# Expert tiles: rows fetched six tiles ahead and in front of the stores, weights four ahead, intermediate tiles in the scan's memory

## What was changed

Three things change in the experts' phase. The buffers for rows go from 4 to 9, and each row fetch is issued six tiles ahead, placed in front of the store in the queue, where it was two ahead and behind the store. The buffers for weights go from 4 to 5 and their fetches are four tiles ahead, not three. The tiles `act1` and `hid` are no longer allocated: they lie in the memory of `upto` and `cont`, which the routing's scan has used before.

```diff
--- before.py
+++ after.py
@@ -978,8 +978,8 @@
     NT = dram["tile_start"].shape[1]
     WIDE = dram["pair_w"].shape[1]
     HALF = P // 2
-    KEEP_X, KEEP_W, KEEP_Y = 4, 4, 3
-    AHEAD = 3
+    KEEP_X, KEEP_W, KEEP_Y = 9, 5, 3
+    AHEAD, EARLY = 4, 6
     QUARTER = NB // 4
     WHOLE = 1.5 * 2 ** 23
     with ExitStack() as ctx:
@@ -999,8 +999,8 @@
         xt = [m.sb(f"e_xt{u}", [P, 2, ROW]) for u in range(KEEP_X)]
         wt = [m.sb(f"e_wt{u}", [P, WIDE]) for u in range(KEEP_W)]
         xT = [m.sb(f"e_xT{u}", [P, TILE]) for u in range(2)]
-        act1 = [m.sb(f"e_act1{u}", [P, 3, TILE]) for u in range(2)]
-        hid = [m.sb(f"e_hid{u}", [P, 3, TILE]) for u in range(2)]
+        act1, hid = [[t[:].rearrange("p q b -> p (q b)")[:, u * 3 * TILE:(u + 1) * 3 * TILE].rearrange("p (c t) -> p c t", c=3)
+                      for u in range(2)] for t in (upto, cont)]
         yT = [m.sb(f"e_yT{u}", [P, TILE]) for u in range(2)]
         yw = [m.sb(f"e_yw{u}", [P, 2, 2, D]) for u in range(2)]
         ys = [m.sb(f"e_ys{u}", [P, 2, D]) for u in range(KEEP_Y)]
@@ -1046,13 +1046,13 @@
                     sp.dma_start(back_rows[i * TILE:(i + 1) * TILE, :].rearrange("(h p) c -> p h c", p=P),
                                  ys[i % KEEP_Y][:]).then_inc(stored[i % KEEP_Y], 16)
 
-                fetch(0)
-                fetch(1)
+                for i in range(EARLY):
+                    fetch(i)
                 for i in range(NT + 2):
+                    if there(i + EARLY):
+                        fetch(i + EARLY)
                     if there(i - 2):
                         store(i - 2)
-                    if there(i + 2):
-                        fetch(i + 2)
                 for u in range(KEEP_Y):
                     sp.wait_ge(stored[u], 16 * len(range(u, NT, KEEP_Y)))
 
@@ -1177,7 +1177,7 @@
                         if i >= 2:
                             act.wait_ge(wide_hid, i - 1)
                             act.wait_ge(tail_hid, i - 1)
-                        a1 = act1[i % 2][:].rearrange("p c t -> p (c t)")
+                        a1 = act1[i % 2].rearrange("p c t -> p (c t)")
                         nc.scalar.activation(a1[:, 0:2 * TILE], b1[:, 0, :], ACT.Silu).then_inc(wide_act, 1)
                         act.wait_ge(tail_made, i + 1)
                         nc.scalar.activation(a1[:, 2 * TILE:], b1[:, 1, 0:TILE], ACT.Silu).then_inc(tail_act, 1)
@@ -1278,7 +1278,7 @@
                         dve.wait_ge(wide_made, i + 1)
                         if i >= 2:
                             dve.wait_ge(y_made, i - 1)
-                        a1, hd = [t[i % 2][:].rearrange("p c t -> p (c t)") for t in (act1, hid)]
+                        a1, hd = [t[i % 2].rearrange("p c t -> p (c t)") for t in (act1, hid)]
                         nc.vector.tensor_tensor(hd[:, 0:2 * TILE], b3[:, 0, :], a1[:, 0:2 * TILE], ALU.mult)\
                             .then_inc(wide_hid, 1)
                         dve.wait_ge(tail_act, i + 1)
```

## The program it belongs to

```python
flat = _rmsnorm(x, ln2_w).reshape(-1, Cx)
probs = jax.nn.softmax(flat @ router_w.T, axis=-1)
tp, ti = jax.lax.top_k(probs, TOPK)                 # TOPK = 2 of NE = 8
tp = tp / (jnp.sum(tp, axis=-1, keepdims=True) + 1e-09)
weights = jnp.sum(tp[..., None] * jax.nn.one_hot(ti, NE, dtype=flat.dtype), axis=1)
out = jnp.zeros_like(flat)
for e in range(NE):
    hh = jax.nn.silu(flat @ w1[e].T) * (flat @ w3[e].T)   # hidden size 170
    out = out + weights[:, e:e + 1] * (hh @ w2[e].T)
return x + out.reshape(Bx, Tx, Cx)
```

## The kernel as it stood

| | us |
|---|---|
| time, median of 2 runs (lowest, highest) | 3142.4 (3122.49, 3162.31) |
| the profiled execution, its time | 3119.09 |
| its span | 3117.2 |
| PE busy over the span | 2259.6 (72%) |
| DVE busy | 1662.5 (53%) |
| GpSimd busy | 1582.6 (51%) |
| ScalarE busy | 1376.1 (44%) |
| tile loop of the experts, first PE transpose to last weighting | 994.1 to 1585.7 |
| one row fetch (130 KB), issue to landing, median | 2.3 |
| one weight fetch, issue to landing, median | 3.5 |
| one store (64 KB), issue to landing, median | 1.6 |

### Profiler output for the unedited kernel

The page is one execution under the profiler, slowest core; times in us unless marked ns, Lnnn a source line. Parts: engine busy times, 40 slices in busy tenths (PEclk is TensorE's granted clock), DMA queues, the critical chain, the costliest instruction groups (busy, mean ns, idle before and its releaser), DMA issues. The chain is left out here.

```text
span 3117.2 us, 51907 instructions
## 1 busy us (share of the span) xinstructions
PE 2259.6 (72%) x18588; PEld 1583.1 (51%) x18588; DVE 1662.5 (53%) x3445; ACT 1376.1 (44%) x2802; POOL 1582.6 (51%) x1921
## 2 busy tenths in 40 slices
PE   6998599996001767666626887888888788888386
PEld 6887477774001333333314565555556555565265
DVE  4896477775600222222234667766666776666624
ACT  1443266664000222222213656666665666666442
POOL 5661144442376222222117667778766777765271
PEclk9997599997555778888766668777666877776587
DMA  1110400000012222222210000000000000000002
GB/s 44 38 41 9 163 2 2 2 2 2 19 53 70 70 77 77 79 74 78 76 44 10 5 4 5 5 4 5 5 5 4 5 5 5 3 1 1 4 1 55
DMA packets 97275, 89.85 MB, mean 29 GB/s; under 512 B 55373, under 2 KB 82893, under 8 KB 97040
## 3 DMA queue, kind: packets, MB, share of 16 engines
q0 software_dynamic: 21616, 49.41, 5.2%
q1 hardware_dynamic: 75424, 37.32, 4.5%
HBM read 55.90 MB, written 30.79 MB: 28 GB/s over the span
## 5 line engine op out<-in xcount | busy, mean ns | idle before, releaser
L1471 POOL TENSOR_TENSOR d_decay<-d_later,d_posg 128x768 f32<-128x768 f32 x128 | 232.6, 1818 | 302.1 <-DVE d_later L1870 302.1
L1105 PE MATMUL e_X<-ident,e_xt 128*128 128x128 f32 x182 | 45.3, 335 | 378.3 <-DMA e_xt<-sent_rows 375.6
L1512 PE MATMUL d_T<-ident,d_p 128*128 128x128 f32 x768 | 169.1, 341 | 182.6 <-ACT d_pT L1646 106.3
L1870 DVE TENSOR_TENSOR_SCAN d_later<-d_cont,d_ex 128x768 f32<-128x768 f32 x128 | 232.2, 1814 | 81.4 <-ACT d_ex L1664 81.4
L1087 POOL TENSOR_TENSOR e_ys<-e_yw 128x128 f32<-128x128 f32 x91 | 41.4, 455 | 443.0 <-DVE e_yw L1272 443.0
L1512 PEld LDWEIGHTS d_T<-ident,d_p 128*128 128x128 f32 x768 | 111.8, 173 | 252.6 <-issue 240.7
L1105 PEld LDWEIGHTS e_X<-ident,e_xt 128*128 128x128 f32 x182 | 20.1, 155 | 418.3 <-DMA e_xt<-sent_rows 218.4
L1282 DVE TENSOR_TENSOR e_hid<-e_h,e_act 128x512 f32<-128x512 f32 x91 | 62.9, 692 | 312.7 <-ACT e_act L1181 312.7
L1170 ACT ACTIVATE e_xT<-e_X,e_ln 128x256 f32<-128x256 f32 x91 | 43.2, 474 | 411.3 <-PE e_X L1105 411.3
L1831 DVE TENSOR_REDUCE d_mx<-d_S 128x4 f32<-128x512 f32 x128 | 88.5, 692 | 238.9 <-PE d_S L1499 238.9
L1272 DVE TENSOR_TENSOR e_yw<-e_B,e_xt 128x256 f32<-128x256 f32 x91 | 38.6, 425 | 309.4 <-PE e_B L1144 309.4
(11 more groups left out here) (375 smaller groups left out, 6433.8 us busy)
## 6 DMA issues: line engine op xcount, KB each, us to landing
sent_rows<-b_blank SPq DMA_DIRECT2D x14, 845.0 KB, 12.8
e_xt<-sent_rows SPq DMA_DIRECT2D x91, 130.0 KB, 2.3
back_rows<-e_ys SPq DMA_DIRECT2D x91, 64.0 KB, 1.6
out_h<-g_Y SPq DMA_DIRECT2D x8, 512.0 KB, 4.0
rows<-in_table,idx POOLq DMA_INDIRECT x128
sent_rows<-moe_rows,slot POOLq DMA_INDIRECT x128, 2.3
d_moe<-back_rows,slot POOLq DMA_INDIRECT x128, 2.4
e_wt<-in_pair_w,e_pair POOLq DMA_INDIRECT x91, 3.5
```

The source lines that it names most:

```text
L1471: pool.tensor_tensor(decay[u][:], later[u][:, 0:2 * SEG].rearrange("p (e s) -> p e s", e=2), posg[:, h:h + 2, :], ALU.mult).then_inc(U["pl ...
L1512: last = nc.tensor.transpose(bT[:, t * P:(t + 1) * P], p2[K % KEEP_P][:, e, t * P:(t + 1) * P], ident[:])
L1870: nc.vector.tensor_tensor_scan(later[u][:, 1:1 + 2 * SEG], cont[:], ex[u][:].rearrange("p e s -> p (e s)"), 0.0, ALU.mult, ALU.add)\
```

## Measured

The edit saved 9.3% of the run time.

| | before | after |
|---|---|---|
| time, median of 2 runs, us | 3142.4 (3122.49, 3162.31) | 2850.15 (2843.25, 2857.05) |
| ratio, 95% interval | | 0.907 (0.8805 to 0.9335) |
| profiled execution: time, span, us | 3119.09, 3117.2 | 2857.05, 2855.0 |
| tile loop, first transpose to start of the last weighting, us | 994.1 to 1585.7: 591.6, 6.5 a tile | 994.0 to 1307.1: 313.1, 3.44 a tile |

A forecast was written before the change was run, and what follows sets the result against it. The experts' tile loop was taken as bound by a ring, row fetch behind store: 592 us less 177 of wait is 415, and 337 at a higher clock. The gain of 255 us from 3140 gives about 2885, range 2840 to 2985.

The forecast's parts named there:

- The ring and not an engine bounds the loop: Experts' tile loop: fetch queued behind a store that waits for an earlier tile's sum; PE idles 177.4 us, 2.0 a tile.
- No other engine, and not the DMA engines, would bind: Experts' tile loop at 3.39 us a tile: ScalarE needs 1.83 us, GpSimd 1.4, DMA share from 0.26 to about half.
- The clock rises when the gaps go: Experts' tile loop: without gaps PE gets nearly the high clock, 3.7 us a tile, 337 us.
- the wait of 177: Experts' tile loop: PE's 177.4 us idle for rows, all on the path, goes, leaving 415 us at the present clock.
- The rival: Experts' tile loop: PE without pauses is held at the low clock, 6.3 us a tile, kernel ends at about 3120.
- The split of the gain into wait and clock: Experts' tile loop: 592 less 177 of wait is 415; clock is the difference to 308, taken only down to 337.
- the fallback of the prediction: Whole kernel: if the clock stays as it is, only the wait goes, and the time is about 2970 us.

## Afterwards

### Why the prediction was right, and where a size was off

**The main cause.** The measured gain is that the row fetch no longer closes a ring through every turn of PE. Before, the fetch for the next tile was issued only behind a store that waits for work of that same turn, and it landed when PE had nothing left to do: 2.38 us from the start of its issue to the transposes, in the median, of which PE was idle for 2.2. With only the distance of the fetch raised from two tiles to three (five buffers), the kernel took 2857.19 us, a ratio of 0.9195, and the tile loop 322.3 us instead of 591.6. With six ahead and nothing done to the order in the queue or to the weights it took 2829.41 us, a ratio of 0.9075, against 0.907 for the whole change. The distance, with the buffers that it needs, is the change; the rest rides along. The shared memory only makes room: it frees 12,288 bytes of each partition, where five more row buffers and one more of weights take 5,200 and 2,304. The version with five row buffers, which holds 269 of the 278.5 us, does without it.

**The ring and not an engine bounds the loop: right, but with half of what closes it.** The prediction put the ring down to the store in front of the fetch. With the fetch in front of the store, two tiles ahead and four buffers as before, PE still waited in nearly every turn: the fetch then left 0.03 us after VectorE's weighting, which frees its buffer. So both were in the way: the buffer came free in the same turn, only 0.94 us before the store let the fetch through. After the change PE is busy 311 of 313 us and waits for rows only before the first tile. It is now the bound: 3.44 us a tile, over the 3.39 us that two undisturbed turns of the trace before had shown.

**No other engine, and not the DMA engines, would bind: right.** Their share of time went from 0.26 to 0.51 and the row fetch's median landing from 2.3 to 2.6 us, both hidden. The Trainium skill ("DMA: Bandwidth & Descriptors", section "Rules for kernel authors") advises to issue a DMA early and to wait for it late, so that its fixed cost overlaps with the computing. The trace agrees: the distance brought the gain, though the median landing grew. For a DMA that GpSimd issues, the same page of the Trainium skill puts this fixed part at about 2.0 us (section "Anatomy of one DMA — SWDGE (gpsimd) path"). The DMAs here that the SyncE queue issues took 2.2 us or more for a fetch before and after the change, and 1.6 us in the median for a store.

**The clock rises when the gaps go: right, and too small.** The prediction took 3.7 us a tile for a clock a little under full. The granted clock was 0.99, and a tile took 3.44: (3.70 - 3.44) x 91 = 24 us, most of the 35 us between the 2885 that were forecast and the 2850.15 that were measured. This is the term that was mis-sized; the other 11 us are less than the 40 us between the two executions before. Two sums at its sides do not come out as written: 3140 less the wait of 177 is 2963 and not 2970, and 3140 less all of 592 - 308 is 2856 and not 2845. The rival, a PE that is held at 1.2 GHz when it works without pauses, is refuted: it got 2.4 GHz in nearly all of the loop, with the hidden layer's matmuls at 1.57 us in 90 of 91 turns and at 2.93 in the first.

**The split of the gain into wait and clock: one order of two, and not what the clock alone brings.** The prediction took the 177 us of PE idle time as what the wait costs, and the other 107 as the clock's, of which it counted 78. Nine idle transposes per tile in PE's gap, with the fetch left as it was, raised the granted clock from 0.82 to 0.97 and shortened the loop by 54.5 us, from 591.6 to 537.1. So if the clock is mended first, it brings about 55 of the 278.5 us, and the ring about 224 after it. By PE's busy time, 409 against 311 us, the clock would bring about 98 with the wait already gone; both splits add up to the same. Idle time at the low clock understates what a ring still costs at the high one: a part of each round is PE's own work, and when that gets faster, more of the rest is idle. The total came out because a sum of both terms does not depend on their order; the fallback of the prediction, "if the clock stays as it is", is shown by no run.

**The order in the queue does something, but only alone.** With the fetch in front of the store and still two tiles ahead, the kernel took 2974.63 us, a ratio of 0.954. The fetch left 0.03 us after the weighting instead of 0.97, and the transposes started 2.23 us after the start of the fetch's issue instead of 2.38 (medians): 1.09 us a tile, 99 us by the count of 91. From the 537.1 us of the ring at nearly full clock this leads to 438; 428.6 were measured. The rest down from 591.6, some 64 us, is put down to the clock, 0.99 instead of 0.82; no run separates it. I had expected 80 us and 30 by the clock. Added to six tiles of distance, the order brings nothing that these runs can tell: both lie at 0.907.

**What the profile of the changed kernel adds.** Its span is 262.2 us shorter and its loop 278.5; the decay attention behind it took 17 us more. The same code took 1222.7 us before and 1209.9 to 1222.8 in four variants of the kernel, so 1239.8 is the longest of six. The change touches nothing there, and whether this is its effect is not shown.

**Left open.** The weights' part was not run alone. That it brings nothing beside the early rows is shown; that it brings nothing by itself is likely, since in the trace before PE's waits in the loop were for rows and never for `e_wt`. What the 12 us are by which the loop started earlier in two of the kernels (980 us instead of 992 to 994), ahead of any edit, is not settled either; it is there after the first 200 us of the program, by when these two had done 1234 and 1245 matmuls and the others 1159 to 1169. Nor was it run whether more buffers alone, with the fetch in front of the store and still two tiles ahead, would end the wait.

### What to carry to other kernels

When an engine waits for a DMA in each turn of a loop, compare how late the data come with the length of a turn: here 2.0 us late in the mean (177.4 us over 91 tiles), 2.7 in one turn shown, against a turn of 3.4 us, so one tile of distance more, at one buffer more, was enough for all but some 18 of 91 tiles, and those were late by 1.2 us at most. Then look at what holds the fetch: what stands in front of it in its queue, for a store drags along everything that it waits for, and who frees its buffer. And price the removed ring as the old turn less the engine's own turn at the clock that it will have, not as the idle time in the rows. The Trainium skill ("TensorE: Matmul & The Clock Gate", section "HAM oscillation — how this bites in real kernels") tells of a loop that waits for data in each turn and falls to the low clock in it. The trace before agrees in part: PE was idle for 2.2 us of a turn in the median, and the hidden layer's matmuls ran at the duration of the low clock (2.8 to 2.93 us) in 14 of 91 turns, at that of the high one (1.57 to 1.65) in 46, and in between in the others. The mean granted was 0.82, and 0.99 after.

### What the hardware showed that I had not expected

- The high clock didn't need a PE without gaps. With the fetch in front of the store PE idled 110 of 429 us, in gaps of 1.1 to 1.7 us (median 1.2), and had 0.99 of the clock; in the kernel before it idled 183 of 592 us, in gaps of 0.8 to 3.4 us (median 2.2), and had 0.82. What between these decides wasn't tried.
- More work made the loop shorter: nine transposes a tile that nobody uses took 54.5 us off it.
- One fetch's issue in the SyncE queue took 0.47 us where it followed the store and 0.36 us where it preceded it (medians of 91). In the changed kernel, where it leaves right behind the store of the turn before, it took 0.47 us again.
